# A graph-attention layer behind an attention layer: W's load by halves of its row blocks, and the neighbour sums in pairs of 64 columns

## The chip, the cores and the metric

The kernel runs on one core of a Trainium2 chip. The metric is the device time of one execution in microseconds; a kernel's time is the median over its runs. Engines: PE (matrix products), DVE (VectorE), ACT (ScalarE), POOL (GpSimd), SP (SyncE, which here only issues loads).

## What is computed

96 nodes with 1024 features, all in float32. A multi-head attention layer over a graph mask, then a graph-attention layer, each with a residual and a layer normalisation:

```
q = x @ wq.T + bq ; k = x @ wk.T + bk ; v = x @ wv.T + bv
q2 = heads(q @ wiq.T + biq) ; k2 = heads(k @ wik.T + bik) ; v2 = heads(v @ wiv.T + biv)
attn = softmax(q2 k2^T / 8 + mask)                # 16 heads of 64
x1 = layernorm(x + (attn v2) @ wo.T + bo)
h = x1 @ W ; al = h @ a_l ; ar = h @ a_r
e = exp(-leaky_relu(al[src] + ar[dst], 0.1))
h' = segment_sum(e * h[dst], src) / (segment_sum(e, src) + 1e-5)
out = layernorm(x1 + elu(h'))
```

## The kernel before

**Weights.** Seven 1024 x 1024 matrices come in 28 tiles of 256 output rows, 1 MB each, in the order wq (tiles 0 to 3), wk (4 to 7), wiq (8 to 11), wik (12 to 15), wv (16 to 19), wiv (20 to 23), wo (24 to 27). A tile lands in one of six `raw` slots; DVE transposes it in two halves in 32 x 32 blocks (`transpose_tile`, L623) into one of six `wt` slots; PE multiplies. A slot of `raw` is loaded again when its tile has been transposed; a slot of `wt` is written again when PE is done with its tile.

**Loads.** Each tile is split over two issuing queues: SP issues bands 0 and 1 (`EVEN_BANDS`), ACT bands 2 and 3. SP has nothing else to do and issues in order. ACT issues a tile where `LOADS_AT` puts it: behind the evacuation of tile t it issues the tiles `LOADS_AT[t]`, and what stands behind the issue on ACT waits until the queue has taken it. `load` (L317) appends a quarter of W (`gat_w`, 1 MB, into `gat_w_sb`/`w_cols`) behind each tile in `GAT_W_AFTER`, 14, 15, 16 and 17; quarter g is columns 256 g to 256 g + 255 of all rows (L315). So W is only of use when all four quarters are there.

**PE.** `column_products` (L901) handles tiles 0 to 19: even tiles in pairs of 64 columns (64 records in the profile, since each float32 product is two), odd ones with all 128 (32 records). Before tile t it waits until evacuation t - 2 has been done (`acc_read`). After tile 12 come the products that count edges (L954), which need POOL's `dst_val` and ACT's `place_dst` groups, after tile 16 the scores. `row_products` (L915) handles tiles 20 to 23 (wiv) and waits, every second k in tile 20, for the evacuations 16, 17, 18 and 19. Then, written out by hand: the transposes of the probabilities (L1017), `mix_heads` (L981), `transpose_mixed` (L989), `project` (L1005) for wo, `graph_products` (L1050), the transposes of y (L1088), `sum_neighbours` (L1067: eight products of 128 columns, x1 with attention), and `summed_products` (L1076).

**ACT.** For tiles 0 to 19: `evacuate` (L483, two per tile), then the loads of `LOADS_AT`, then at tiles 3 to 7 `place_dst` (L507 five times, L510), at tiles 16 and 17 `add_up`, at tile 18 `exps(0)` and `add_up`. Behind tile 19 follow the other `exps`, the rest of `add_up` and the evacuations of the mix.

**Products with a.** h @ a is computed as x1 @ (W a). W a needs 16 products of W's eight row chunks with the two halves of a: 14 on POOL (L433), each summed by ACT (`add_up`, L501), with two buffers between them, and two on DVE (L712, `products_with_a`). POOL waits for `gat_a_spread`, 2 (the two transposes at L761, at tiles 13 and 14) and for all four parts of W. Then POOL adds the eight row chunks up (`wsum`, L435 and L437). PE waits for the sums in front of L1050, and for `wsum` in front of L1058.

**DVE.** Between the transposes of tiles: `compare_keys` at 6 to 9, `read_edges` and `build_mask` at 15, `read_count` at 17, `mask_scores` (L676, L681) behind tiles 17 to 20, `invert_rowsums` (L748) at 24 and 25, `divide_mix(0)` (L723) and `evacuate_oT(0)` (L729) behind tile 25, then tiles 26 and 27.

Of the kernel before, what the change touches and what calls it, by code (L numbers as in the profile page):

```python
# [30 lines left out]
def build(nc, x, src, dst, edge_type_5, etw, wq, bq, wk, bk, wv, bv, wiq, biq, wik, bik, wiv, biv, wo, bo,  # L31
# [4 lines left out]
    N, F = x.shape  # L36
    P = 128
    KC = F // P
# [21 lines left out]
    TR = 256  # L60
# [4 lines left out]
    T_WQ, T_WK, T_WIQ, T_WIK, T_WV, T_WIV, T_WO = [TPM * m for m in range(7)]  # L65
    BANDED_OUT = (T_WQ, T_WK, T_WV, T_WO)

    GAT_W_AFTER = (14, 15, 16, 17)

    BANK_ORDER = (0, 2, 1, 3)  # L70

# [5 lines left out]
    HALVED_LOADS = 3  # L77

    LOADS_AT = {0: (5,), 1: (6,), 2: (7,), 3: (8, 9), 4: (10, 11), 5: (12,), 6: (13,), 7: (14,), 9: (15,), 10: (16,),
                12: (17,), 13: (18,), 14: (19,), 15: (20,), 16: (21, 22), 17: (23,), 18: (24,)}  # L80

    EVEN_BANDS, ODD_BANDS = (0, 1), (2, 3)

# [4 lines left out]
    with ctx:  # L88
# [221 lines left out]
        def load_gat_w(queue, g, bands):  # L310

            gw = gat_w.rearrange("(a k b) n -> a b k n", a=4, k=KC)
            cols = slice(TR * g, TR * g + TR)
            for a in bands:
                queue.dma_start(w_cols[32 * a:32 * a + 32, :, cols], gw[a, :, :, cols]).then_inc(gat_w_in[g], 16)  # L315

        def load(queue, tile, bands):  # L317

# [21 lines left out]
        def _(pool):  # L340
# [84 lines left out]
                                    .to_broadcast([EP, EC, N]), ALU.mult).then_inc(val_ready, 1)  # L425

            pool.wait_ge(gat_a_spread, 2)
            for g in range(4):
                pool.wait_ge(gat_w_in[g], 64)
            for turn, (k, side) in enumerate(POOL_SIDES):  # L430
                if turn >= 2:
                    pool.wait_ge(wa_ready, turn - 1)
                nc.gpsimd.tensor_tensor(wa_prod[:, turn % 2, :], w_cols[:, k, :], gat_a_all[:, side, :], ALU.mult  # L433
                                        ).then_inc(wa_prod_ready, 1)
            link(nc.gpsimd.tensor_tensor(wsum[:, :], w_cols[:, 0, 0:3 * P], w_cols[:, 1, 0:3 * P], ALU.add))  # L435
            for k in range(2, KC):
                ins = nc.gpsimd.tensor_tensor(wsum[:, :], wsum[:, :], w_cols[:, k, 0:3 * P], ALU.add)  # L437
                if k < KC - 1:
                    link(ins)
                else:  # L440
                    ins.then_inc(wsum_ready, 1)
# [6 lines left out]
        def _(act):  # L448
# [78 lines left out]
            for tile in range(T_WIV):  # L527
                evacuate(tile, tile)
                if tile == 2:
                    act.wait_ge(edge_psum, 1)  # L530
                    nc.scalar.activation(edge_cols[:, :, :], misc[3][0:EP, 0:4 * EC].rearrange(
                        "p (k c) -> p k c", k=4), ACT.Copy).then_inc(edge_cols_ready, 1)
                    nc.scalar.activation(gat_a_cols[:, :], misc[3][:, P:P + NA], ACT.Copy
                                         ).then_inc(gat_a_cols_ready, 1)
                for later_tile in LOADS_AT.get(tile, ()):
                    load(act, later_tile, ODD_BANDS)
                if tile == 3:
                    act.wait_ge(edge_cols_ready, 1)
                    act.wait_ge(pool_const, 1)
                for g in DST_GROUPS.get(tile, ()):  # L540
                    place_dst(g)
                if tile == 12:

                    act.wait_ge(etw_pre, 1)
                    link(nc.scalar.activation(etw_a[:, :], etw_a[:, :], ACT.Exp))
                    nc.scalar.activation(etw_a[:, :], etw_a[:, :], ACT.Ln, bias=1.0).then_inc(etw_ln, 1)
                if tile in (16, 17):
                    add_up((tile - 16,))
                if tile == 18:
                    exps(0)  # L550
                    add_up((2,))
            exps(2)
            load(act, T_WO + 1, ODD_BANDS)
            add_up((3,))
            exps(1)
            add_up((4,))
            exps(3)
            load(act, T_WO + 2, ODD_BANDS)
            add_up((5,))
            evacuate_probsT((0, 2))  # L560
            evacuate_v2(0)
            load(act, T_WO + 3, ODD_BANDS)
            add_up((6, 7, 8))
            evacuate_probsT((1, 3))
            add_up((9,))
            evacuate_v2(1)
            add_up(range(10, POOL_TURNS))
            act.wait_ge(mean_psum, 1)
            nc.scalar.activation(mean_rows[:, :], misc[1][:, 0:N], ACT.Copy).then_inc(mean_rows_ready, 1)
            act.wait_ge(rstd_ready, 1)  # L570
# [26 lines left out]
        def _(dve):  # L597
# [106 lines left out]
            def products_with_a(ks):  # L704

                dve.wait_ge(gat_a_spread, 2)
                for g in range(4):
                    dve.wait_ge(gat_w_in[g], 64)
                for i, k in enumerate(ks):
                    if i:  # L710
                        dve.wait_ge(wa_dve_ready, i)
# [38 lines left out]
            for tile in range(1, TILES):  # L750
                transpose_tile(tile)
                if tile == ETW_AT:
# [2 lines left out]
                                                   in1=etw_all[:, :], op0=ALU.mult, op1=ALU.min  # L755
                                                   ).then_inc(etw_pre, 1)
                    dve.wait_ge(xT_ready, 2)
                if tile in (13, 14):
                    side = tile - 13
                    dve.wait_ge(gat_a_cols_ready, 1)  # L760
                    nc.vector.transpose(gat_a_all[:, side, :].rearrange("p (m r) -> p m r", r=32),  # L761
                                        gat_a_cols[:, side * NA // 2:(side + 1) * NA // 2].rearrange(
# [93 lines left out]
        def _(pe):  # L856
# [205 lines left out]
            def sum_neighbours(half):  # L1062

                pe.wait_ge(x1_ready, half + 1)
                for k in range(4):
                    c = (4 * half + k) * P
                    last = nc.tensor.matmul(sums_banks[half][:, k * N:(k + 1) * N], x1_banded[:, c:c + P],  # L1067
                                            attention[:, :], start=True, stop=True)
                last.then_inc(sums_psum, 1)

            def summed_products(piece):
# [6 lines left out]
                last.then_inc(agg_psum, 1)  # L1078

            for g in range(4):  # L1080
                pe.wait_ge(gat_w_in[g], 64)
            pe.wait_ge(yT_ready, 4)
            pe.wait_ge(wa_ready, POOL_TURNS)
            pe.wait_ge(wa_dve_ready, 2 * KC - POOL_TURNS)
# [57 lines left out]
```

## Time and profile before

| | us |
|---|---|
| median of 3 runs | 146.01 (145.89 to 147.04) |
| the profiled execution | 146.3 |
| its span in the profile | 144.5 |
| PE busy | 128.6 (89% of the span) |
| DVE busy | 103.5 (72%) |
| POOL busy | 77.1 (53%) |
| ACT busy | 53.6 (37%) |

The span is measured inside one profiled execution, from its first to its last instruction; the device time has 1.8 us around it. Busy times overlap between engines. ACTq and SPq are the sequencers of ACT and SP: their rows show the time that the issue of a load takes, and an engine's own work can run beside its sequencer. The mean rate of the loads is 240 GB/s over the span.

### The profile page before, as it was taken

The numbers are of one execution on the slowest core, as the hardware profiler recorded it, in microseconds if no ns is written. First come the engines' busy times: TensorE is split into PE (matmuls) and PEld (weight loads), VectorE is DVE, ScalarE is ACT, GpSimd is POOL, SyncE is SP. The second block draws the span as 40 slices with busy tenths as digits, with TensorE's granted clock in tenths as the row PEclk, the third lists the DMA queues.
The fourth block names the chain that finished last, engine by engine and source line by source line (L and its number), as shares of the span: only waits on it lengthen the run. The fifth ranks groups of instructions, "written<-read, shape, count | busy, mean of one in ns | idle before, by whom it ended". The sixth has DMA issues, their size and how long they took to land.

```text
span 144.5 us, 3832 instructions
## 1 busy us (share of the span) xinstructions
PE 128.6 (89%) x1558; PEld 115.9 (80%) x1558; DVE 103.5 (72%) x205; ACT 53.6 (37%) x158; POOL 77.1 (53%) x76
## 2 busy tenths in 40 slices
PE   5779949999999699999999787999999999999920
PEld 5768939988899599999999785778789998887810
DVE  0367548799999999479384999987894765745462
ACT  3202120176870810212110469997774300153210
POOL 6998699999101370000009576699999993100010
PEclk9999995999999999999999999999999999999995
DMA  4999999999999999999999999999800000000003
GB/s 113 262 306 312 338 345 347 349 281 346 348 348 350 348 347 350 348 348 347 346 349 348 347 352 346 348 348 346 213 7 5 7 0 0 5 0 0 0 0 109
DMA packets 36178, 34.71 MB, mean 240 GB/s; under 512 B 2984, under 2 KB 35952, under 8 KB 36160
## 3 DMA queue, kind: packets, MB, share of 16 engines
q1 hardware_dynamic: 17920, 17.37, 39.5%
q10 hardware_dynamic: 17696, 16.98, 38.4%
q8 instruction: 12, 0.20, 0.6%
q0 software_dynamic: 544, 0.12, 0.5%
q14 instruction: 6, 0.05, 0.1%
HBM read 34.06 MB, written 0.39 MB: 238 GB/s over the span
## 4 chain that ended last, share of the span: by engine, by line
DMA 28%; PE 25%; issue 14%; DVE 11%; ACTq 10%; ACT 7%; POOLq 0%; POOL 0%; DVEq 0%
DMA raw<-in_L_gnn_wv 9%; DMA raw<-in_L_gnn_wik 9%; PE wide L915 9%; PE misc L1005 8%; DMA raw<-in_L_gnn_wq 8%; DVE wt L623 7%; ACTq L300 5%; ACTq L315 4%; PE acc L901 4%; ACT apart L507 3%; DMA x_nodes<-in_x 3%; PE acc L981 2%; PE acc L1050 1%; ACT late L510 1%; ACT kT L483 1%
## 5 line engine op out<-in xcount | busy, mean ns | idle before, releaser
L623 DVE STREAM_TRANSPOSE wt<-raw 128x1024 f32<-128x1024 f32 x56 | 66.0, 1220 | 17.5 <-DMA raw<-in_L_gnn_wq 6.8
L901 PE MATMUL acc<-xT,wt 128*64 128x96 f32 (+1 forms) x576 | 41.9, 262 | 4.6 <-DVE wt L623 4.6
L901 PEld LDWEIGHTS acc<-xT,wt 128*64 128x64 f32 (+1 forms) x576 | 39.7, 159 | 7.2 <-issue 5.0
L433 POOL TENSOR_TENSOR wa_prod<-gat_w_sb,gat_a_all 128x1024 f32<-128x1024 f32 x14 | 30.4, 2187 | 28.2 <-DMA gat_w_sb<-in_L_gnn_W 22.7
L501 ACT ACTIVATE wa_prod<-wa_prod 128x1024 f32<-128x1024 f32 x14 | 14.8, 1057 | 10.4 <-DVE wt L623 5.5
L915 PE MATMUL wide<-wt,vT 128*96 128x256 f32 x64 | 14.5, 380 | 1.0 <-DVE wt L623 1.0
L901 PE MATMUL acc<-qT,wt 128*64 128x96 f32 (+1 forms) x192 | 13.2, 258 | 1.4 <-ACT q2T L483 1.4
L901 PEld LDWEIGHTS acc<-qT,wt 128*64 128x64 f32 (+1 forms) x192 | 12.6, 155 | 1.9 <-ACT q2T L483 1.6
L915 PEld LDWEIGHTS wide<-wt,vT 128*96 128x96 f32 x64 | 10.1, 163 | 4.1 <-issue 1.1
L901 PE MATMUL acc<-kT,wt 128*64 128x96 f32 (+1 forms) x192 | 13.1, 257 | 0.0
L901 PEld LDWEIGHTS acc<-kT,wt 128*64 128x64 f32 (+1 forms) x192 | 12.7, 155 | 0.2
L445 POOL TENSOR_TENSOR small<-small 96x1 f32<-96x1 f32 x2 | 1.1, 566 | 19.1 <-DVE small L692 19.1
L1005 PE MATMUL misc<-qT,wt 128*64 128x96 f32 x256 | 11.3, 248 | 0.0
L1005 PEld LDWEIGHTS misc<-qT,wt 128*64 128x64 f32 x256 | 10.7, 137 | 0.6 <-issue 0.4
L507 ACT ACTIVATE apart<-node_ids,edge_cols 128x96 f32<-128x96 f32 x25 | 7.2, 364 | 8.7 <-issue 7.1
L437 POOL TENSOR_TENSOR wsum<-wsum,gat_w_sb 128x384 f32<-128x384 f32 x6 | 7.3, 1220 | 0.5
L634 DVE SCALAR_TENSOR_TENSOR scratch<-misc,edge_cols,later 128x128 f32<-128x128 f32 x25 | 7.0, 343 | 0.0
L483 ACT ACTIVATE qT<-acc,biasT 128x96 f32<-128x96 f32 x8 | 2.3, 337 | 11.3 <-PE acc L901 11.3
L417 POOL TENSOR_SCALAR probs<-probs 128x2400 bf16<-128x2400 bf16 x1 | 6.3, 6300 | 0.1
L423 POOL TENSOR_TENSOR late<-late,edge_work 128x2400 bf16<-128x2400 bf16 x1 | 4.2, 4212 | 3.4 <-ACT late L510 3.4
L492 ACT ACTIVATE probs<-probs,small 96x96 f32<-96x96 f32 x16 | 5.8, 373 | 0.5 <-DVE small L681 0.5
L1050 PE MATMUL acc<-gat_w_sb,vT 128*96 128x256 f32 (+1 forms) x32 | 5.9, 330 | 0.0
(170 smaller groups left out, 158.9 us busy)
## 6 DMA issues: line engine op xcount, KB each, us to landing
raw<-in_L_gnn_wk SPq DMA_DIRECT2D x8, 256.0 KB, 12.7
raw<-in_L_gnn_wk ACTq DMA_DIRECT2D x8, 256.0 KB, 12.0
raw<-in_L_gnn_wiq SPq DMA_DIRECT2D x8, 256.0 KB, 12.3
raw<-in_L_gnn_wiq ACTq DMA_DIRECT2D x8, 256.0 KB, 10.8
raw<-in_L_gnn_wik SPq DMA_DIRECT2D x8, 256.0 KB, 11.0
raw<-in_L_gnn_wik ACTq DMA_DIRECT2D x8, 256.0 KB, 11.4
gat_w_sb<-in_L_gnn_W SPq DMA_DIRECT2D x8, 256.0 KB, 11.8
gat_w_sb<-in_L_gnn_W ACTq DMA_DIRECT2D x8, 256.0 KB, 12.7
```

Source lines behind the costliest of these rows:

```text
L300: queue.dma_start(to, rows[:, :, 256 * a:256 * a + 256]).then_inc(raw_in[slot], 16)
L417: nc.gpsimd.tensor_scalar(src_hot, src_hot, 0.0, None, ALU.is_equal).then_inc(src_hot_ready, 1)
L433: nc.gpsimd.tensor_tensor(wa_prod[:, turn % 2, :], w_cols[:, k, :], gat_a_all[:, side, :], ALU.mult).then_inc(wa_prod_ready, 1)
L437: ins = nc.gpsimd.tensor_tensor(wsum[:, :], wsum[:, :], w_cols[:, k, 0:3 * P], ALU.add)
L501: nc.scalar.activation(wa_prod[:, turn % 2, :], wa_prod[:, turn % 2, :], ACT.Copy, accum_out=wa[:, k, side:side + 1]).then_inc(wa_ready, 1)
L507: last = nc.scalar.activation(apart[:, j, :], node_ids[:, :], ACT.Square, scale=-1.0, bias=edge_cols[:, 1, DG * g + j:DG * g + j + 1])
L623: nc.vector.transpose(o, i).then_inc(wt_ready, 1)
L634: last = nc.vector.scalar_tensor_tensor(out=junk[0:EP, at + j * EP:at + (j + 1) * EP], in0=misc[g % 4][0:EP, j * EP:(j + 1) * EP], scalar= ...
L901: last = nc.tensor.matmul(acc[turn % 2][c:c + cols, j * N:(j + 1) * N], wt[:, slot, at:at + cols], rhs[:, k, :], start=(k == 0), stop=(k = ...
L915: last = nc.tensor.matmul(wide[t // 2][0:N, (t % 2) * TR:(t % 2 + 1) * TR], vT[:, k, :], wt[:, slot, k * TR:(k + 1) * TR], start=(i == 0), ...
L1005: last = nc.tensor.matmul(misc[2 + t // 2][c:c + PROJECT_COLS, i * N:(i + 1) * N], wt[:, tile % NWT, at:at + PROJECT_COLS], oT[:, k, :], s ...
L1050: last = nc.tensor.matmul(acc[part][0:N, 0:cols.stop - cols.start], yT[:, k, :], gat_w_sb[:, k, cols], start=(k == 0), stop=(k == KC - 1))
```

## The change

W is now cut in four blocks of the same size another way: block g is rows' chunks k 0 to 3 (g = 0, 1) or 4 to 7 (g = 2, 3), and columns 0 to 511 or 512 to 1023. Blocks 0 and 1, the first half of the row chunks, go behind tiles 12 and 13, blocks 2 and 3 behind 23 and 24. A block is loaded in four pieces of 128 KB per queue where it was two of 256 KB. ACT issues tiles 17 to 21 behind the evacuations 11 to 15, one earlier each than before; 22 stays behind 16, 23 behind 17 and 24 behind 18. POOL does the eight products of chunks 0 to 3 and their part of `wsum` first, waits for blocks 2 and 3, and does the rest. ACT's `add_up` moves: turns 0 to 4 behind tiles 13 to 17, 5 behind 18, and so on. The transposes of a move to tiles 10 and 11. `sum_neighbours` takes each product of 128 columns as a pair of 64.

```diff
--- before.py
+++ after.py
@@ -65,7 +65,7 @@
     T_WQ, T_WK, T_WIQ, T_WIK, T_WV, T_WIV, T_WO = [TPM * m for m in range(7)]
     BANDED_OUT = (T_WQ, T_WK, T_WV, T_WO)
 
-    GAT_W_AFTER = (14, 15, 16, 17)
+    GAT_W_AFTER = (12, 13, 23, 24)
 
     BANK_ORDER = (0, 2, 1, 3)
 
@@ -77,7 +77,7 @@
     HALVED_LOADS = 3
 
     LOADS_AT = {0: (5,), 1: (6,), 2: (7,), 3: (8, 9), 4: (10, 11), 5: (12,), 6: (13,), 7: (14,), 9: (15,), 10: (16,),
-                12: (17,), 13: (18,), 14: (19,), 15: (20,), 16: (21, 22), 17: (23,), 18: (24,)}
+                11: (17,), 12: (18,), 13: (19,), 14: (20,), 15: (21,), 16: (22,), 17: (23,), 18: (24,)}
 
     EVEN_BANDS, ODD_BANDS = (0, 1), (2, 3)
 
@@ -310,9 +310,12 @@
         def load_gat_w(queue, g, bands):
 
             gw = gat_w.rearrange("(a k b) n -> a b k n", a=4, k=KC)
-            cols = slice(TR * g, TR * g + TR)
-            for a in bands:
-                queue.dma_start(w_cols[32 * a:32 * a + 32, :, cols], gw[a, :, :, cols]).then_inc(gat_w_in[g], 16)
+            ks = slice(KC // 2 * (g // 2), KC // 2 * (g // 2) + KC // 2)
+            for q in range(2 * (g % 2), 2 * (g % 2) + 2):
+                cols = slice(TR * q, TR * q + TR)
+                for a in bands:
+                    queue.dma_start(w_cols[32 * a:32 * a + 32, ks, cols], gw[a, :, ks, cols]
+                                    ).then_inc(gat_w_in[g], 16)
 
         def load(queue, tile, bands):
 
@@ -425,15 +428,25 @@
                                     .to_broadcast([EP, EC, N]), ALU.mult).then_inc(val_ready, 1)
 
             pool.wait_ge(gat_a_spread, 2)
-            for g in range(4):
-                pool.wait_ge(gat_w_in[g], 64)
-            for turn, (k, side) in enumerate(POOL_SIDES):
-                if turn >= 2:
-                    pool.wait_ge(wa_ready, turn - 1)
-                nc.gpsimd.tensor_tensor(wa_prod[:, turn % 2, :], w_cols[:, k, :], gat_a_all[:, side, :], ALU.mult
-                                        ).then_inc(wa_prod_ready, 1)
+            def products(turns):
+
+                for turn in turns:
+                    k, side = POOL_SIDES[turn]
+                    if turn >= 2:
+                        pool.wait_ge(wa_ready, turn - 1)
+                    nc.gpsimd.tensor_tensor(wa_prod[:, turn % 2, :], w_cols[:, k, :], gat_a_all[:, side, :], ALU.mult
+                                            ).then_inc(wa_prod_ready, 1)
+
+            for g in range(2):
+                pool.wait_ge(gat_w_in[g], 128)
+            products(range(0, KC))
             link(nc.gpsimd.tensor_tensor(wsum[:, :], w_cols[:, 0, 0:3 * P], w_cols[:, 1, 0:3 * P], ALU.add))
-            for k in range(2, KC):
+            for k in range(2, KC // 2):
+                link(nc.gpsimd.tensor_tensor(wsum[:, :], wsum[:, :], w_cols[:, k, 0:3 * P], ALU.add))
+            for g in range(2, 4):
+                pool.wait_ge(gat_w_in[g], 128)
+            products(range(KC, POOL_TURNS))
+            for k in range(KC // 2, KC):
                 ins = nc.gpsimd.tensor_tensor(wsum[:, :], wsum[:, :], w_cols[:, k, 0:3 * P], ALU.add)
                 if k < KC - 1:
                     link(ins)
@@ -544,27 +557,26 @@
                     act.wait_ge(etw_pre, 1)
                     link(nc.scalar.activation(etw_a[:, :], etw_a[:, :], ACT.Exp))
                     nc.scalar.activation(etw_a[:, :], etw_a[:, :], ACT.Ln, bias=1.0).then_inc(etw_ln, 1)
-                if tile in (16, 17):
-                    add_up((tile - 16,))
+                if 13 <= tile < 18:
+                    add_up((tile - 13,))
                 if tile == 18:
                     exps(0)
-                    add_up((2,))
+                    add_up((5,))
             exps(2)
             load(act, T_WO + 1, ODD_BANDS)
-            add_up((3,))
+            add_up((6,))
             exps(1)
-            add_up((4,))
+            add_up((7,))
             exps(3)
             load(act, T_WO + 2, ODD_BANDS)
-            add_up((5,))
             evacuate_probsT((0, 2))
             evacuate_v2(0)
             load(act, T_WO + 3, ODD_BANDS)
-            add_up((6, 7, 8))
+            add_up((8, 9))
             evacuate_probsT((1, 3))
-            add_up((9,))
+            add_up((10,))
             evacuate_v2(1)
-            add_up(range(10, POOL_TURNS))
+            add_up(range(11, POOL_TURNS))
             act.wait_ge(mean_psum, 1)
             nc.scalar.activation(mean_rows[:, :], misc[1][:, 0:N], ACT.Copy).then_inc(mean_rows_ready, 1)
             act.wait_ge(rstd_ready, 1)
@@ -705,7 +717,7 @@
 
                 dve.wait_ge(gat_a_spread, 2)
                 for g in range(4):
-                    dve.wait_ge(gat_w_in[g], 64)
+                    dve.wait_ge(gat_w_in[g], 128)
                 for i, k in enumerate(ks):
                     if i:
                         dve.wait_ge(wa_dve_ready, i)
@@ -755,8 +767,8 @@
                                                    in1=etw_all[:, :], op0=ALU.mult, op1=ALU.min
                                                    ).then_inc(etw_pre, 1)
                     dve.wait_ge(xT_ready, 2)
-                if tile in (13, 14):
-                    side = tile - 13
+                if tile in (10, 11):
+                    side = tile - 10
                     dve.wait_ge(gat_a_cols_ready, 1)
                     nc.vector.transpose(gat_a_all[:, side, :].rearrange("p (m r) -> p m r", r=32),
                                         gat_a_cols[:, side * NA // 2:(side + 1) * NA // 2].rearrange(
@@ -1064,8 +1076,10 @@
                 pe.wait_ge(x1_ready, half + 1)
                 for k in range(4):
                     c = (4 * half + k) * P
-                    last = nc.tensor.matmul(sums_banks[half][:, k * N:(k + 1) * N], x1_banded[:, c:c + P],
-                                            attention[:, :], start=True, stop=True)
+                    for u in range(0, P, PROJECT_COLS):
+                        last = nc.tensor.matmul(sums_banks[half][u:u + PROJECT_COLS, k * N:(k + 1) * N],
+                                                x1_banded[:, c + u:c + u + PROJECT_COLS],
+                                                attention[:, :], start=True, stop=True)
                 last.then_inc(sums_psum, 1)
 
             def summed_products(piece):
@@ -1078,7 +1092,7 @@
                 last.then_inc(agg_psum, 1)
 
             for g in range(4):
-                pe.wait_ge(gat_w_in[g], 64)
+                pe.wait_ge(gat_w_in[g], 128)
             pe.wait_ge(yT_ready, 4)
             pe.wait_ge(wa_ready, POOL_TURNS)
             pe.wait_ge(wa_dve_ready, 2 * KC - POOL_TURNS)
```

## Rows read from the trace of the kernel before

**Rows 1.** The page: share of the DMA engines and their rate in 40 slices.

```profile
DMA  4999999999999999999999999999800000000003
GB/s 113 262 306 312 338 345 347 349 281 346 348 348 350 348 347 350 348 348 347 346 349 348 347 352 346 348 348 346 213 7 5 7 0 0 5 0 0 0 0 109
```

**Rows 2.** The chain that ended last, in order of time: start us, us, what.

```profile
21.51 5.42 PE acc L901 x32
...
103.57 0.55 PE misc L989 x4
...
118.91 1.90 PE acc L1050 x8
```

**Rows 3.** The timeline of DVE: start us, us, engine line op, [idle before <-releaser].

```profile
60.93 2.37 DVE L623 STREAM_TRANSPOSE wt<-raw 128x1024 f32<-128x1024 f32 x2 [2.10 <-DMA raw<-in_L_gnn_wik]
...
78.92 2.37 DVE L623 STREAM_TRANSPOSE wt<-raw 128x1024 f32<-128x1024 f32 x2 [2.05 <-DMA raw<-in_L_gnn_wv]
...
96.89 2.37 DVE L623 STREAM_TRANSPOSE wt<-raw 128x1024 f32<-128x1024 f32 x2 [0.60 <-DMA raw<-in_L_gnn_wo]
...
100.28 2.37 DVE L623 STREAM_TRANSPOSE wt<-raw 128x1024 f32<-128x1024 f32 x2 [0.94 <-DVE small L748]
```

**Rows 4.** The timeline of ACT and its issuing queue ACTq, several stretches, 1 to 89 us.

```profile
1.25 3.83 ACTq L307 DMA_DIRECT2D raw<-in_L_gnn_wq  x8
...
39.38 1.22 ACTq L300 DMA_DIRECT2D raw<-in_L_gnn_wik  x1
...
43.62 3.30 ACTq L315 DMA_DIRECT2D gat_w_sb<-in_L_gnn_W  x2
...
49.07 0.34 ACT L483 ACTIVATE q2T<-acc,biasT 128x96 f32<-128x96 f32 x1
...
86.09 0.38 ACT L492 ACTIVATE probs<-probs,small 96x96 f32<-96x96 f32 x1 [0.52 <-DVE small L681]
...
87.54 1.04 ACT L501 ACTIVATE wa_prod<-wa_prod 128x1024 f32<-128x1024 f32 x1
...
88.58 0.55 ACT L483 ACTIVATE vT<-acc,biasT 128x96 f32<-128x96 f32 x2
```

**Rows 5.** The timeline of PE, 20 to 50 us and from there to 89.

```profile
30.17 3.81 PE L901 MATMUL acc<-xT,wt 128*128 128x96 f32 x32
...
34.45 2.86 PE L901 MATMUL acc<-xT,wt 128*64 128x96 f32 x64
...
41.68 6.60 PE L901 MATMUL acc<-qT,wt 128*64 128x96 f32 x96
...
49.70 6.60 PE L901 MATMUL acc<-qT,wt 128*64 128x96 f32 x96 [1.42 <-ACT q2T L483]
...
80.31 2.86 PE L901 MATMUL acc<-xT,wt 128*64 128x96 f32 x64 [0.73 <-DVE wt L623]
83.81 3.78 PE L901 MATMUL acc<-xT,wt 128*128 128x96 f32 x32 [0.63 <-DVE wt L623]
88.54 7.12 PE L915 MATMUL wide<-wt,vT 128*96 128x256 f32 x32 [0.95 <-DVE wt L623]
```

**Rows 6.** Windows of the span: engines' busy time and records, PEclk, DMA share, GB/s.

```profile
18.00:20.00 2.00, 1.53 (x29) 1.22 (x23) 0.00 (x0) 0.94 (x4) 1.85 (x3) 1.00 1.10 345
20.00:22.00 2.00, 0.49 (x3) 0.52 (x4) 1.88 (x2) 0.00 (x0) 2.00 (x1) 0.91 1.10 347
22.00:24.00 2.00, 2.00 (x11) 2.00 (x11) 1.34 (x2) 0.00 (x0) 1.99 (x1) 0.50 1.10 346
...
141.00:142.00 1.00, 0.00 (x0) 0.00 (x0) 0.78 (x2) 0.00 (x0) 0.00 (x0) 0.55 0.00 0
```

**Rows 7.** The timeline of POOL, and of PE in the tail.

```profile
94.16 17.78 POOL L433 TENSOR_TENSOR wa_prod<-gat_w_sb,gat_a_all 128x1024 f32<-128x1024 f32 x8 [0.48 <-ACT wa_prod L501]
...
126.86 2.00 PE L1067 MATMUL misc<-attention,scratch 96*128 96x96 f32 x16
128.70 0.81 PE L1115 MATMUL wide<-late,attention 96*96 96x384 f32 x2
```

## Prediction, made before the changed kernel was run

> **What bounds the kernel now.** I read the page's slices first [rows 1]. The sixteen DMA engines are nine or ten tenths busy from the second slice to the twenty-eighth, some 101 us, from the fifth slice on at 338 to 352 GB/s (one slice of 281); afterwards they are all but silent. A tile of 1.05 MB therefore takes 3.0 us to arrive. The transposes of DVE show it [rows 3]: tile 18 starts at 78.92 us after a wait for its load, tile 24 at 96.89, six tiles and 17.97 us later. Up to about 100 us the loads pace the kernel.
>
> The chain of waits [rows 2] says where loads hand over to compute. PE's transposes of the mix (L989, 103.57) follow `divide_mix(0)`, which follows on DVE the transpose of tile 25 (both halves, 100.28 to 102.65 [rows 3]). Tile 25 arrives 3 us after 24, so at 100 us: this is a gate. PE has no gap in front of L989 either: it comes from tile 20 (88.54 [rows 5]) without one, so the gate and PE are level, and a delay of either moves the end one for one. PE works without a gap from there to 118.9 (L1050), and the graph part is a fixed sequence.
>
> The third view is PE's timeline [rows 5]. PE runs without a gap from tile 10 (49.70) to the end of tile 17 (80.31 less a wait of 0.73, 79.6), then waits 0.73, 0.63 and 0.95 us for transposes before tiles 18, 19 and 20. Those 2.3 us are all the slack PE has before the gate. In front of tile 10 it waited 1.42 us for ACT.
>
> The fourth view explains that wait: ACT's own queue [rows 4]. It issues half of each load, and an issue holds it while its queue is full. Block 0 of W (43.62) held ACT 3.30 us, until 46.92. Only then came `place_dst(4)`, 2.15 us up to 49.07, where tile 8 was evacuated, whose products had ended at 44.5 (41.68 + 2.86 [rows 5]). How early an issue can end follows from the arrivals. Tile 15 lands at 60.93, W block 0, just in front of it, at 57.9, tile 13, two places earlier, at 51.9. Their issues ended at 46.92 and 40.60 (39.38 + 1.22), 11.0 and 11.3 us ahead. A place in the queue thus has its earliest issue, whatever fills it.
>
> **The change, part by part.** *Bytes and places.* W stays 4 blocks of 1.05 MB in pieces of 1 KB. The queue's order becomes 12, W0, 13, W1, 14 to 23, W2, 24, W3, 25. Tiles 14 and 15 come later by 6 and 3 us, 17 to 23 earlier by 3 to 6, and tile 25 is in the same place with the same bytes ahead. So the gate at 100.28 stays, and the loads can give nothing. This excludes a gain much beyond that of the sums below.
>
> *ACT at tiles 5 to 7.* LOADS_AT sends 12 behind evacuation 5 and 13 behind 6. W0 takes the place that tile 13 had: its issue ends at 40.6, not at 36.9. Then `place_dst(2)`, 2.15 us, and evacuation 6 (0.55) ends at 43.3. Then tile 13, and W1 in the place that W0 had: to 46.92. `place_dst(3)` ends at 49.07, evacuation 7 at 49.65. PE's column products need two evacuated buffers back: tile 8 waits for evacuation 6, tile 9 for 7, tile 10 for 8. Tile 8 starts at 43.35 (was 41.68), takes 2.86 as the tile of 64 records at 34.45 [rows 5], and ends at 46.2. Tile 9 starts at 49.7, having started at 44.5 before, and PE has stood 3.5 us. It takes 3.8 (the tile of 32 records at 30.17). Tile 14's issue (to 49.9), `place_dst(4)` and evacuation 8 (52.6) are in time, for Pool's values of the edges too: they end by 57, PE asks for them at 64. Tile 10 starts at 53.5, 3.8 us late at full clock. If W's 128 KB pieces cost no more than 256 KB ones this is exact; ACT's eight unblocked pieces of 128 KB took 0.48 us each [rows 4], so blocked ones may add up to some 0.5 us.
>
> *The clock.* The granted clock fell from 1.0 (2.4 GHz) to 0.5 (1.2 GHz) by 22 us, after PE had worked 1.53 us of 18 to 20 and stood 1.98 us behind that [rows 6] (0.49 of 20 to 22). It fell again in 141 to 142, with PE idle. The 1.42 us in front of tile 10 did not lower it. The new stop of 3.5 us, with another of 1.75 us just before it, is on the side of the falls. The tile at 21.51 took 5.42 us for 32 records [rows 2], its kin at 30.17 took 3.81: the price is 1.6 us. Bounds are 0 and 3.2 (two such tiles); I take 1.6. The Trainium skill, page TensorE: Matmul & The Clock Gate, Part 1, holds that the half rate is the default and that only activity releases the full one. By that rule a long stop costs a slow stretch, and the trace's fall at 22 us agrees; by a clock that never falls the sum would be 1.6 us smaller.
>
> *SP's queue* has nothing but loads and needs no engine. It issues sixteen pieces of W instead of eight, in the same places, and its waits for a free raw slot are met: tile 22 needs 16 transposed (73.4 below) and has its place 11 us ahead of 85.
>
> *From tile 10 to tile 20.* Tile 10 starts at 53.5 + 1.6 = 55.1, 5.4 late. DVE is not late: the tiles 14 to 17 are transposed by 63.3, 66.2, 73.4 and 75.7, PE wants them at 67, 71, 75 and 81. From 17 on DVE has scores to mask (1.2 us a tile), which wait for PE now: the first at 80.6, then 3.5 us a tile (2.37 for the transpose), tile 20 transposed at 91.2. PE reaches tile 20 at 55.1 + 29.9 + 2.9 + 3.8 = 91.7, against 88.54. The old 2.3 us of waits are used up: 3.1 late.
>
> *ACT at tiles 17 to 19.* The sums `add_up(0)` to `(4)` behind tiles 13 to 17 take 1.05 us of ACT each and its evacuations are then waiting for PE, so they are free. Behind evacuation 17 (85.0) ACT issues tile 23 and W2, eight pieces, behind 18 tile 24 and W3, six. Its queue has run nearly empty, so I take 0.48 us each and not the blocked 1.4 us for 256 KB: to 88.9 and, with `add_up(4)` on the engine meanwhile, to 91.9. Then `exps(0)` 1.45 (86.09 to 87.54), `add_up(5)` 1.05 and evacuation 19 0.55 [rows 4], done at 95.0. `row_products` of tile 20 wants that at its seventh k of eight, 91.7 + 2.7 = 94.4. PE waits 0.6 us more (0 to 3, the top with 0.7 us a piece, half of a blocked one of 256 KB). At L989 PE is 3.7 us late.
>
> *Products with a, and wsum.* Pool starts at 57.9 and not behind W3 at 76. Its eight first products and four rows of wsum are done before W3 lands, at 97 to 99. Six products of 2.2 us (eight took 17.78 [rows 7]) end by 112.5, the last sum by 113.8, wsum by 118. PE asks for the sums at 118.8 and for wsum 6 us later, both 3 us later still in the new kernel: hidden, by 5 us. Moving the two transposes of a (1.2 us each) to tiles 10 and 11 lies under DVE's waits for tiles 13 and 14.
>
> *The tail.* `sum_neighbours` runs 16 records in 126.86 to 128.70, 1.84 us to the next matmul [rows 7]. A tile in pairs of 64 takes 2.86 against 3.81: 1.84 x 2.86 / 3.81 = 1.38, a gain of 0.45 us. PE has no wait behind it, so it reaches the end. Bounds 0 and 0.9 (half). The Trainium skill, page TensorEngine Tiling (Array Packing), Key Properties, says that a change of tiling mode drains the engine, which speaks against the pairs; by it a few tenths would go back. From tile 8 (pairs) to 9 (all columns) the trace shows no gap: 6.60 us for the two [rows 5], less than 2.86 + 3.81.
>
> **Sum.** Late at the gate 3.1 + 0.6 = 3.7, less 0.45: +3.25 us. The profiled execution took 146.3 (span 144.5, 1.8 around it), 0.3 above the median of 146.01. So the profile would show a span of 147.8, and the median comes to 146.0 + 3.3 = 149.3.
>
> **Rivals.** (a) *The clock stays up.* The same delays without the 1.6 us: +1.65, 147.7. For it: tile 8 works 2.86 us between the two stops. Against it: the fall by 22 us, behind a stop of 1.98.
> (b) *The stall of ACT doesn't reach the gate.* If the queue takes W0 and W1 early (tile 12's issue was hardly held), evacuations 6 and 7 are in time. Then PE comes early to L989, and the gate of tile 25 holds it: only the sums remain, 145.6. Against it: 3.30 us at 43.62. It decides if W1 is issued 3 us earlier than I say.
> (c) *ACT's fourteen pieces behind 17 and 18 run at 0.7 us or more.* Evacuation 19 comes 2 to 3 us later still: 151.8 or more. For it: a full queue. Against it: ACT's queue is to be empty by then, as tile 22 is served by 85.
> (d) *Faster by over 1%, the other side.* PE's delay absorbed and tile 25 landing over 1 us earlier: only if the DMA queues moved more than 350 GB/s, beyond the 352 of the best slice [rows 1]. It decides from 0.9 us earlier on; with the gate 1.25 earlier and PE with it, 146.0 - 1.25 - 0.45 = 144.3.
>
> A difference of 1%, 1.5 us, is about what a measurement of this kernel can tell from none.
>
> **Chances.** Forecast with the clock's fall 0.38; (a) 0.2; (b) 0.24; (c) 0.12; (d) 0.06. (a) is split about the bound of 1.5 us, 0.09 slower and 0.11 within. Faster 0.06, within 0.35, slower 0.59. The range leaves out (d) and (c): from 145.3 (rival (b) with 0.7 for the sums) to 150.6 (1.3 more for dearer small pieces and evacuation 19). The forecast's own range is 148.6 to 150.6.
>
> **What would show it.** ACT's queue: W0 ending near 40.6 and W1 near 46.9, evacuation 7 near 49.1. PE: a stop of over 3 us in front of tile 9, the granted clock at 0.5 within 50 to 55, no waits for DVE before 18 to 20, L989 near 107.3, and `sum_neighbours` in 1.4 us. If L989 stands at 103.6, rival (b) is right. If PE waits in the middle of tile 20 by more than 1 us, (c). A wait at L1050 for Pool or ACT would show the late half of W uncovered. ACT issues tile 23 at 85, as tile 22 is served, so the loads may run dry there for 2 us; PE comes 3.7 us late to the gate and hides it, and what is beyond 3.7 would be added.

## The result, and the profile after

| | before | changed |
|---|---|---|
| median, us | 145.95 | 155.91 (155.05 to 156.65, 4 runs) |
| ratio | 1 | 1.0665 (95%: 1.0588 to 1.0743) |
| span of the profiled execution, us | 144.5 | 154.3 |
| its device time, us | 146.3 | 156.02 |

The changed kernel is slower by 6.7%, some 10 us. Medians here and below are over all runs of a kernel; ratios leave disturbed executions out, so where the two differ the ratio counts.

The page's clock and loads in 40 slices of 3.86 us:

```profile
PEclk9999995999978699999999999879999999999995
DMA  4999999999999999999999999999800000000003
GB/s 127 282 297 298 341 347 346 349 278 348 349 346 345 350 345 279 340 346 349 228 237 303 336 267 343 350 338 244 167 9 0 4 6 0 0 4 0 0 0 102
```

Against [rows 1] the rate has holes: 279 GB/s in slice 16, 228 and 237 in slices 20 and 21, 267 in slice 24, 244 in 28. The loads end some 7 us later. The clock is down in slices 12 to 14 and again in 26 and 27. Before, it was down only in the seventh, at 22 us, and in the last; in these two it is down now, too.

The timeline of PE:

```profile
44.83 4.26 PE L913 MATMUL acc<-qT,wt 128*64 128x96 f32 x64 [2.46 <-ACT kT L496]
51.00 11.97 PE L913 MATMUL acc<-qT,wt 128*128 128x96 f32 x128 [1.90 <-ACT kT L496]
...
80.92 1.60 PE L981 MATMUL misc<-k2T,q2T 64*96 64x96 f32 x32
...
97.58 6.24 PE L927 MATMUL wide<-wt,vT 128*96 128x256 f32 x20 [1.97 <-ACT vT L496]
...
113.54 0.55 PE L1001 MATMUL misc<-ident,late 96*128 96x96 f32 x4 [1.85 <-DVE late L735]
...
128.81 1.97 PE L1062 MATMUL acc<-gat_w_sb,vT 128*96 128x256 f32 x8
...
136.89 1.54 PE L1080 MATMUL misc<-attention,scratch 96*64 96x96 f32 x32
138.36 0.89 PE L1129 MATMUL wide<-late,attention 96*96 96x384 f32 x2
```

Tile 8 starts after a wait of 2.46 us, tiles 9 to 11 (128 records at 51.00) after 1.90, both for ACT's `kT`, which is evacuations 6 and 7. Tile 8 alone takes 4.26 where it took 2.86, the 128 records 11.97 where full clock gives 3.8 + 2.9 + 3.8 = 10.5. L989 (now L1001) starts at 113.54, against 103.57 [rows 2]: 9.97 us late. From there to the end of the span it is 40.8 us (before 40.9). All of the loss lies ahead of this gate.

The timeline of ACT and its issuing queue (L317 is W, L300 and L296 are tiles, L496 evacuations):

```profile
37.77 4.24 ACTq L317 DMA_DIRECT2D gat_w_sb<-in_L_gnn_W  x4
...
44.16 0.34 ACT L496 ACTIVATE kT<-acc,biasT 128x96 f32<-128x96 f32 x1
...
45.03 3.20 ACTq L317 DMA_DIRECT2D gat_w_sb<-in_L_gnn_W  x4
...
50.38 0.34 ACT L496 ACTIVATE kT<-acc,biasT 128x96 f32<-128x96 f32 x1
...
56.48 0.34 ACT L496 ACTIVATE q2T<-acc,biasT 128x96 f32<-128x96 f32 x1 [1.83 <-PE acc L913]
...
86.30 0.34 ACT L496 ACTIVATE vT<-acc,biasT 128x96 f32<-128x96 f32 x1 [1.42 <-PE acc L913]
...
88.11 3.10 ACTq L317 DMA_DIRECT2D gat_w_sb<-in_L_gnn_W  x4
...
91.37 1.13 ACTq L300 DMA_DIRECT2D raw<-in_L_gnn_wo  x2
...
93.03 1.42 ACTq L317 DMA_DIRECT2D gat_w_sb<-in_L_gnn_W  x3
...
96.08 0.88 ACTq L300 DMA_DIRECT2D raw<-in_L_gnn_wo  x2
...
96.98 0.55 ACT L496 ACTIVATE vT<-acc,biasT 128x96 f32<-128x96 f32 x2
```

W0 holds ACT 4.24 us (to 42.01), W1 3.20 (to 48.23), evacuations 6 and 7 follow at 44.16 and 50.38. That is the predicted stall. Tile 25 is issued at 96.08, where in the kernel before it went out at 87.7.

The gate itself, in DVE's timeline (the scores behind tile 17 at 81.95, tiles 24 and 25):

```profile
81.95 0.75 DVE L688 SCALAR_TENSOR_TENSOR probs<-misc,mask 96x96 f32<-96x96 f32 x4 [4.83 <-PE misc L981]
...
101.78 2.37 DVE L635 STREAM_TRANSPOSE wt<-raw 128x1024 f32<-128x1024 f32 x2 [1.23 <-DMA raw<-in_L_gnn_wo]
...
110.25 2.37 DVE L635 STREAM_TRANSPOSE wt<-raw 128x1024 f32<-128x1024 f32 x2 [6.02 <-issue]
```

Tile 25 starts at 110.25 and not at 100.28 [rows 3]: 9.97 us late, the same as L989 and the same as the end. PE waited 1.85 us for it at L989, so PE's own delay was 8.1 us and the load's was 10. The issue of tile 25 on ACT and how long its pieces took to land:

```profile
L300 ACTq DMA_DIRECT2D raw<-in_L_gnn_wo x2: 372/420/469, 96.1 to 96.5; - x2
...
DMA to landing us min/median/max: 10.1/11.9/13.7
```

The last of them was issued at 96.5 and took 13.7 us: 110.2, when DVE starts. The load was late, not DVE or its slot.

SP's queue was not full throughout either. What SP waited for (us in total, times, the longest) in front of the loads of wiv (L296) and of the other matrices (L300), in the changed kernel:

```profile
SPq L300 <- DVE wt L635: 12.4, 8, 5.1
SPq L296 <- DVE wt L635: 8.0, 4, 3.7
```

and in front of those of wiv before:

```profile
SPq L296 <- DVE wt L623: 0.7, 1, 0.7
```

A tile can be issued only when DVE has emptied its `raw` slot. SP issues tile 22 at 74.6 us, when tile 16 has been transposed (72.20 + 2.37), and tile 24 at 85.6, behind tile 18 (83.20 + 2.36). By the packets of the trace, ACT's queue moved 0.28 MB and SP's 0.60 in 72 to 75 us, then 0.29 and 0.36 in 75 to 78, and 0.47 and 0.24 in 78 to 81. With both full it is 0.52 each. So ACT's queue ran low first, and SP's, which had moved more meanwhile, had then nothing to move until a slot came free.

### The profile page after: what moved, and what is told of

It reads as the page before. It is cut to its first block, busy times and chain, and to the rows that moved or that the text cites. A ratio compares the mean times of both kernels' runs of the same rounds, so it can differ in the third digit from the quotient of the medians.

```text
span 154.3 us, 3881 instructions
## 1 busy us (share of the span) xinstructions
PE 134.4 (87%) x1574; PEld 120.3 (78%) x1574; DVE 103.0 (67%) x205; ACT 54.2 (35%) x158; POOL 74.9 (49%) x76
## 4 chain that ended last, share of the span: by engine, by line
PE 39%; issue 16%; DMA 15%; ACTq 13%; ACT 10%; DVE 4%; POOLq 0%; POOL 0%; DVEq 0%
PE acc L913 24%; ACTq L317 8%; DMA raw<-in_L_gnn_wq 7%; PE misc L1017 7%; DMA raw<-in_L_gnn_wo 5%; ACT apart L520 4%; ACTq L300 3%; DMA x_nodes<-in_x 3%; DVE wt L635 2%; ACT late L523 2%; ACT kT L496 1%; PE wide L966 1%; PE acc L1062 1%; PE wide L927 1%; ACT probs L505 1%
## 5 line engine op out<-in xcount | busy, mean ns | idle before, releaser
L913 PE MATMUL acc<-qT,wt 128*64 128x96 f32 (+1 forms) x192 | 16.2, 292 | 4.4 <-ACT kT L496 4.4
L913 PEld LDWEIGHTS acc<-qT,wt 128*64 128x64 f32 (+1 forms) x192 | 15.7, 185 | 4.9 <-ACT kT L496 4.7
L927 PE MATMUL wide<-wt,vT 128*96 128x256 f32 x64 | 16.5, 413 | 2.0 <-ACT vT L496 2.0
L927 PEld LDWEIGHTS wide<-wt,vT 128*96 128x96 f32 x64 | 11.0, 178 | 6.1 <-ACT vT L496 2.4
L1017 PE MATMUL misc<-qT,wt 128*64 128x96 f32 x256 | 11.3, 248 | 0.0
L1017 PEld LDWEIGHTS misc<-qT,wt 128*64 128x64 f32 x256 | 10.7, 137 | 0.6 <-issue 0.4
L496 ACT ACTIVATE qT<-acc,biasT 128x96 f32<-128x96 f32 x8 | 2.3, 337 | 11.6 <-PE acc L913 11.6
L688 DVE SCALAR_TENSOR_TENSOR probs<-misc,mask 96x96 f32<-96x96 f32 x16 | 2.9, 235 | 4.8 <-PE misc L981 4.8
```

What stands on the lines that cost most here:

```text
L913: last = nc.tensor.matmul(acc[turn % 2][c:c + cols, j * N:(j + 1) * N], wt[:, slot, at:at + cols], rhs[:, k, :], start=(k == 0), stop=(k = ...
L927: last = nc.tensor.matmul(wide[t // 2][0:N, (t % 2) * TR:(t % 2 + 1) * TR], vT[:, k, :], wt[:, slot, k * TR:(k + 1) * TR], start=(i == 0), ...
L1017: last = nc.tensor.matmul(misc[2 + t // 2][c:c + PROJECT_COLS, i * N:(i + 1) * N], wt[:, tile % NWT, at:at + PROJECT_COLS], oT[:, k, :], s ...
```

## The experiments

**Each place of W alone.** The changed kernel with one line edited. `early_old` puts the first two blocks back where they were (shown), `late_old` the last two (12, 13, 16, 17), `both_old` all four (14 to 17).

```diff
-    GAT_W_AFTER = (12, 13, 23, 24)
+    GAT_W_AFTER = (14, 15, 23, 24)
```

> The changed kernel, with its blocks of W behind tiles 14, 15, 23 and 24: the early two in the places of before. Theory E (the early blocks behind 12 and 13 hold ACT in front of evacuations 6 and 7, PE stops and slows, ACT then issues its loads late and tile 25 lands late): nearly all of the 10 us goes, 145.5 to 148 us. Theory L (the fourteen pieces behind 23 and 24 on ACT, and SP's wait for a raw slot, make tile 25 late): 153 to 156 us.

> The changed kernel, with its blocks of W behind tiles 12, 13, 16 and 17: the late two in the places of before, the early two as changed. Theory E: still 152 to 156 us. Theory L: 146 to 149 us.

> The changed kernel, with all four blocks of W behind tiles 14 to 17, as before; what is left of the change is the cut into halves of the rows, the order on POOL and ACT, the earlier loads behind evacuations 11 to 15, and the pairs. Theory E: 145 to 147 us. Theory L: 145 to 147 us too. If it is over 148, the order of sums and loads on ACT costs by itself, and neither place explains it.

| W behind | median, us | ratio to before (95%) |
|---|---|---|
| 14, 15, 16, 17 (both_old) | 145.72 | 0.9976 (0.9962 to 0.9989) |
| 12, 13, 16, 17 (late_old) | 149.57 | 1.0226 (1.0204 to 1.0247) |
| 14, 15, 23, 24 (early_old) | 151.46 | 1.0338 (1.0291 to 1.0384) |
| 12, 13, 23, 24 (the change) | 155.91 | 1.0665 (1.0588 to 1.0743) |

Each of the two theories (E, the early blocks, and L, the late ones) explains a part, and neither the whole. By ratios and 146 us, the early blocks cost 2.5%, 3.7 us; the late ones 3.6%, 5.3 us; together 6.9%, 10.1 us, 1.1 more than their sum. At the gate the two add up less well: L1001 starts 3.0 us late in early_old, 3.7 in late_old and 10.0 in the change. What else the change does (halves of the rows, the order on POOL and ACT, earlier loads behind evacuations 11 to 15, the pairs) costs nothing: both_old is 0.24% under before, and the pairs alone are 0.22% under it (sums_only, below).

What the early blocks do shows in late_old. The timeline of PE:

```profile
42.88 2.86 PE L913 MATMUL acc<-qT,wt 128*64 128x96 f32 x64 [2.22 <-ACT kT L496]
49.04 13.43 PE L913 MATMUL acc<-qT,wt 128*128 128x96 f32 x128 [3.30 <-ACT kT L496]
```

And its windows (the column behind POOL is the granted clock):

```profile
45.00:48.00 3.00, 0.75 (x19) 0.56 (x14) 3.00 (x7) 1.66 (x6) 0.53 (x2) 1.00 1.12 349
48.00:51.00 3.00, 1.96 (x9) 1.96 (x10) 3.00 (x3) 2.63 (x9) 0.00 (x0) 0.62 1.08 347
51.00:54.00 3.00, 3.00 (x16) 3.00 (x16) 3.00 (x4) 0.94 (x3) 2.49 (x1) 0.50 1.10 345
54.00:57.00 3.00, 3.00 (x38) 2.91 (x39) 2.98 (x3) 0.57 (x2) 1.72 (x2) 0.74 1.10 348
```

PE stops 2.22 and 3.30 us for evacuations 6 and 7. It works 0.75 us of 45 to 48, and the clock is at 0.50 from 49 to 55. The 128 records take 13.43 us, 3.0 more than at full clock.

What the late blocks do shows in early_old. The windows, with the loads' rate in the last column:

```profile
75.00:78.00 3.00, 3.00 (x46) 2.91 (x43) 2.68 (x9) 0.76 (x3) 1.14 (x1) 1.00 1.10 348
78.00:81.00 3.00, 3.00 (x44) 2.91 (x45) 2.96 (x8) 1.30 (x4) 2.00 (x1) 1.00 1.11 332
81.00:84.00 3.00, 3.00 (x55) 2.88 (x52) 2.96 (x8) 0.00 (x0) 0.00 (x0) 1.00 1.13 283
84.00:87.00 3.00, 2.99 (x25) 2.77 (x25) 2.97 (x8) 1.61 (x4) 0.80 (x1) 1.00 1.12 251
87.00:90.00 3.00, 2.35 (x11) 1.47 (x9) 3.00 (x4) 1.45 (x9) 1.56 (x1) 1.00 1.11 345
```

The timeline of PE in tile 20:

```profile
91.64 4.56 PE L927 MATMUL wide<-wt,vT 128*96 128x256 f32 x20 [2.29 <-ACT vT L496]
```

The timeline of DVE at tile 25:

```profile
103.32 2.37 DVE L635 STREAM_TRANSPOSE wt<-raw 128x1024 f32<-128x1024 f32 x2 [4.96 <-issue]
```

From 78 to 87 the loads fall to 332, 283 and 251 GB/s, although PE is still on time. Counted by queue, SP's moved 0.53, 0.60 and 0.48 MB in these three windows, ACT's 0.46, 0.24 and 0.27 (in 84 to 87 that is 90 GB/s, and not the 47 of an expectation below). ACT's queue had run dry, and SP's took over only 0.08 MB of it. Tile 25 starts at 103.32 on DVE, 3 us late, and PE waits 2.29 us in the middle of tile 20 for evacuation 19 (ACT's `vT`), which stands behind W3's pieces. The gate and what follows it:

```profile
106.61 0.55 PE L1001 MATMUL misc<-ident,late 96*128 96x96 f32 x4 [2.55 <-DVE late L735]
107.00 2.91 PE L927 MATMUL wide<-wt,vT 128*96 128x256 f32 x8
```

```profile
108.00:111.00 3.00, 3.00 (x19) 2.00 (x19) 3.00 (x3) 1.06 (x2) 2.56 (x2) 0.50 0.00 0
```

PE waits another 2.55 us at the gate, so its stop in tile 20 is hidden in this trace: the load decides. And the clock falls behind that wait. The eight records of L927 take 2.91 us where the changed kernel has 1.89, the 32 of L1017 behind them 2.15 and not 1.54. So of the late loss of 5.3 us some 3.0 are tile 25's and 1.6 the slow clock behind the gate.

**The pairs alone**, on the kernel before.

```diff
-                    last = nc.tensor.matmul(sums_banks[half][:, k * N:(k + 1) * N], x1_banded[:, c:c + P],
-                                            attention[:, :], start=True, stop=True)
+                    for u in range(0, P, PROJECT_COLS):
+                        last = nc.tensor.matmul(sums_banks[half][u:u + PROJECT_COLS, k * N:(k + 1) * N],
+                                                x1_banded[:, c + u:c + u + PROJECT_COLS],
+                                                attention[:, :], start=True, stop=True)
```

> The kernel before, with only the neighbour sums in pairs of 64 columns. Both theories: 0.2 to 0.45 us faster than before, a ratio of 0.997 to 0.999; the changed kernel's trace has 0.22 us less from L1123 to L1090 than before. If the pairs cost a drain, no gain or a small loss.

145.74 us, ratio 0.9978 (0.9963 to 0.9993): a gain of 0.3 us. In the changed kernel's timeline above, the records run from 136.89 to 138.36, 1.47 us where they took 1.84 [rows 7]. This version, both_old and act_places (below) are the fastest of the study, by a quarter of a per cent; between them nothing can be told.

**ACT's halves of W0 and W1 at their old places**, SP's at the new ones, on late_old.

```diff
+    ACT_W_AFTER = (14, 15, 16, 17)
...
-            if tile in GAT_W_AFTER:
-                load_gat_w(queue, GAT_W_AFTER.index(tile), bands)
+            places = GAT_W_AFTER if bands == EVEN_BANDS else ACT_W_AFTER
+            if tile in places:
+                load_gat_w(queue, places.index(tile), bands)
```

> late_old (12, 13, 16, 17), but ACT issues its halves of W0 and W1 behind 14 and 15 while SP keeps 12 and 13. Theory E1 (it is the issue on ACT in front of evacuations 6 and 7 that costs, not the order of arrival): PE has no stop over 1.5 us in front of tiles 8 and 9, 145.5 to 147 us. If the early place costs by its order of arrival, 149 to 150 us as late_old.

145.84 us, ratio 0.9975 (0.9951 to 1.0). PE's longest stop in front of tiles 8 to 10 is 1.34 us. The early loss is the issue on ACT in front of evacuations 6 and 7, wholly. SP's halves of W0 and W1 keep the early places of late_old here and cost nothing; ACT's halves went back in the order of arrival, too, with their issue.

**PE kept busy in its two stops**, on late_old, with idle products of the identity.

```diff
+    FILL = {8: 9, 9: 14}
...
+                    for _ in range(FILL.get(tile, 0)):
+                        nc.tensor.matmul(wide[1][:, 0:P], ident[:, :], ident[:, :], start=True, stop=True)
                     pe.wait_ge(acc_read, turn - 1)
```

> late_old (12, 13, 16, 17) with idle products of the identity on PE, 9 in front of tile 8 and 14 in front of tile 9, about as long as PE's stops of 2.2 and 3.3 us there. They compute nothing that is used. If the clock's fall is worth its 3 us (128 records took 13.43 us at 49.04, where 3.8 + 2.9 + 3.8 is 10.5): granted clock 1.00 from 48 to 57 and 146.3 to 147.5 us. If PE's delay is hidden by the loads anyway: 149 to 150 us.

146.33 us, ratio 1.0002 (0.9987 to 1.0016) against late_old's 1.0226. The same windows:

```profile
45.00:48.00 3.00, 3.00 (x27) 3.00 (x28) 3.00 (x4) 2.34 (x8) 0.54 (x2) 1.00 1.10 345
48.00:51.00 3.00, 2.98 (x27) 2.79 (x27) 3.00 (x4) 2.60 (x10) 0.17 (x1) 1.00 1.10 346
51.00:54.00 3.00, 3.00 (x57) 2.91 (x57) 3.00 (x4) 0.86 (x4) 3.00 (x1) 1.00 1.11 343
```

The clock stays at 1.00. The evacuations still come late, and the kernel is as fast as before: of the early loss of 3.7 us the clock's fall is 3.3. The stops by themselves cost the other 0.4 (1.0002 against both_old's 0.9976); the rest of them is taken up by PE's slack.

**Loads of tiles 22 to 24 one evacuation earlier on ACT**, on early_old.

```diff
-                11: (17,), 12: (18,), 13: (19,), 14: (20,), 15: (21,), 16: (22,), 17: (23,), 18: (24,)}
+                11: (17,), 12: (18,), 13: (19,), 14: (20,), 15: (21, 22), 16: (23,), 17: (24,)}
```

> early_old (blocks of W behind 14, 15, 23, 24) with ACT issuing tile 22 behind evacuation 15, 23 behind 16 and 24 behind 17, each one evacuation earlier, and with 23 and 24 W2 and W3. Theory D (behind 17 the queue of ACT has run dry: in early_old it moved 47 GB/s from 84 to 87 us, and tile 25 waits for what was lost): the dip goes, tile 25 starts on DVE by 101 instead of 103.3, 147 to 149 us. Theory P (the fourteen pieces take ACT's time in front of evacuation 19, wherever they are): 150.5 to 152 us, as early_old.

146.38 us, ratio 1.0005 (0.9989 to 1.0021), against 1.0338. The late loss goes with this edit. It brings W2 and W3 forward with their tiles, too, and the run alone does not part the dry queue from those. The one profile is of the slowest of its four executions, 149.92 us: both queues move their 0.5 MB in 81 to 84 and 84 to 87, so the dip is gone there, but it has another (220 GB/s) in slice 20, PE still waits 1.75 us in tile 20, and tile 25 starts at 104.14. That it starts by 101 in an execution of 146.4, as expected, no trace shows. Theory P as I wrote it, that the pieces cost wherever they stand, falls.

**Mends on the whole change.** First ACT's halves at the old early places with the earlier issues; then, with the places of W untouched, each mend and both.

> The changed kernel (W behind 12, 13, 23, 24 on SP) with ACT's halves of W0 and W1 behind 14 and 15, and tiles 22, 23, 24 issued one evacuation earlier on ACT: both mends together. By theories E1 and D: 146.5 to 149 us, near late_ahead. By the others: 153 to 156 us.

> The changed kernel, its places of W untouched (12, 13, 23, 24), with ACT issuing tiles 22, 23 and 24 (W2 and W3 with them) one evacuation earlier. If the early and the late loss are apart and add: 155.9 less the 5.1 us that this gave in late_ahead, 150 to 152 us. If PE's delay by the early blocks keeps ACT's queue dry all the same: over 153 us.

> The changed kernel with the idle products on PE in front of tiles 8 (10) and 9 (14), unused in the result. If the losses add: 155.9 less 3.2, 152 to 153.5 us, granted clock 1.00 from 42 to 60. If the dry queue takes back what PE gains: 154.5 to 156 us.

> The changed kernel with both mends, the idle products and the earlier issues. If the two causes are the whole: 146 to 148 us. If a third one is left, over 149 us.

| on the change | median, us | ratio (95%) |
|---|---|---|
| ACT's W0, W1 behind 14, 15, and 22 to 24 earlier (both_fixed) | 148.0 | 1.0102 (1.0058 to 1.0145) |
| 22 to 24 earlier (all_ahead) | 153.21 | 1.0269 (1.0179 to 1.0359) |
| idle products (all_warm) | 154.66 | 1.0456 (1.0348 to 1.0565) |
| both (all_both) | 149.31 | 1.0208 (1.0159 to 1.0256) |

The idle products are 10 and 14 in front of tiles 8 and 9. both_fixed lies where it was expected, with 1% of loss left. all_ahead's times spread from 149.3 to 156.0 us, two of the four as slow as the change itself: that it helps is likely, and no more. all_warm gives back 2.1%, 3 us, as in late_old, though its interval is wide. all_both misses its 146 to 148: a loss of 2% stays. That called for one more run.

```diff
-                ... 9: (15,), 10: (16,),
-                11: (17,), 12: (18,), 13: (19,), 14: (20,), 15: (21, 22), 16: (23,), 17: (24,)}
+                ... 9: (15,), 10: (16, 17),
+                11: (18,), 12: (19,), 13: (20,), 14: (21,), 15: (22,), 16: (23,), 17: (24,)}
```

> all_both (149.3 us), with ACT issuing every tile from 17 on one evacuation earlier and not only 22 to 24. If what all_both still loses is the same thing at an earlier place, ACT's queue running dry behind tiles 18 and 19 (slice 20 of its page moves 212 GB/s), then 146.3 to 147.5 us and no slice under 330 GB/s from 60 to 90 us. If it is a third cause (evacuation 19, or the order on POOL): 149 us or more.

146.27 us, ratio 1.0022 (0.9991 to 1.0053). The page:

```profile
PEclk9999996999999999999999999999999999999995
DMA  4999999999999999999999999999800000000003
GB/s 121 268 305 315 341 347 346 347 296 346 349 347 345 349 346 349 349 346 351 346 348 338 347 328 347 342 338 312 211 12 0 7 0 5 0 0 0 5 0 108
```

DVE's timeline at tile 25:

```profile
100.65 2.37 DVE L636 STREAM_TRANSPOSE wt<-raw 128x1024 f32<-128x1024 f32 x2 [0.67 <-DVE small L761]
```

The slices 16 to 21 are back at 346 to 351 GB/s. Behind them some still dip, the 24th to 328 (two below what I had set as the bound up to 90 us), the 28th to 312. Tile 25 is at 100.65, 0.4 us from where it was before. With all of W at its new places, ACT issuing each tile from 17 on one evacuation earlier and the clock held up, the kernel is level with the one before. Against both_old (0.9976) it is 0.5% slower, 0.7 us, of which the stops are 0.4 in early_warm. No third cause of any size is left. The earlier issues from 17 on without the idle products were not run.

## Why the prediction was wrong

The sign and the first mechanism held; the size did not: 149.3 was forecast, with 150.6 as the upper end, and 155.9 was measured. By its own steps:

- *The stall of ACT at tiles 5 to 7*: right in kind and near in size. W0's issue ended at 42.0 and W1's at 48.2, where 40.6 and 46.9 were written; the profiled run was 0.6 us behind the one of before already at the evacuation of tile 2 (27.59 and 26.96), ahead of anything changed, and pieces of 128 KB may be the rest. PE stood 2.46 and 1.90 us, not 1.75 and 3.5.
- *The clock*: right in kind and short in number. I priced one slow stretch at 1.6 us. The changed kernel has three new ones (in tile 8, in tiles 9 to 11, and at 99 to 103 us, after a stop of 1.97 us in tile 20). In late_old, which has the early blocks alone, it is 3.0 us on PE and 3.3 us of the end, the bound of 3.2 that I had named and not taken.
- *The early part as a whole*: 3.1 us forecast, 3.7 measured, but that it is near is in part luck. The forecast was 1.5 us of stops beyond PE's slack and 1.6 of clock; measured are 0.4 and 3.3.
- *"So the gate at 100.28 stays, and the loads can give nothing"*: this is the step that failed. It holds for a queue that never runs dry. Tile 25 has the same place in the queue and the same bytes ahead, but started at 110.25. In the old order W's quarters stood between tiles 14 and 18, so that the tiles behind them had later places, and an issue tied to PE's progress came in time. With W2 and W3 behind 23 and 24 the tiles 18 to 23 have places 6 us earlier, while ACT can issue them only behind an evacuation, and DVE needs 3.5 us a tile there against 3.0 for a load. ACT's queue ran dry, most of what it missed was lost, and tile 25 and its issue came later by the sum. Forecast for what ACT does behind tile 17 were 0.6 us; measured are 5.3 with the late blocks alone and 1.1 more together with the early ones.
- *SP's queue* "needs no engine" and its waits for a free slot "are met": not so. DVE had tile 16 transposed at 74.6 us, near the 73.4 written, but SP's queue was then already short: it moved 0.36 and 0.24 MB in the next two windows. With W2 and W3 behind 23 and 24 SP, too, has to issue tiles 20 to 24 earlier for their places than DVE frees their slots. That SP's shortage follows from ACT's issues shows in all_both and all_both2, which differ in ACT's issues alone. In all_both ACT's queue moves 0.09 MB and SP's 0.52 in 72 to 75 us, then 0.49 and 0.40 in 75 to 78; in all_both2 all four are 0.51 or 0.52.
- *The last paragraph* had the loads running dry behind tile 22 for 2 us, hidden by PE's 3.7. I looked at the queue at tile 23 only, took a tile that is "served by 85" and issued at 85 as nearly in time, and did not follow the same question through tiles 15 to 22. The holes at 60 to 63 and 73 to 81 us were there.
- *ACT at tiles 17 to 19*: 0.6 us forecast, 1.97 us on PE in the changed kernel, 2.29 in early_old. Evacuation 17 began at 86.30, where 85.0 was written, and of the fourteen pieces thirteen took 0.63 us or less, near the 0.48 taken, and one of W2 took 1.61. Evacuation 19 ended at 97.5 and not 95.0. This stop did not set the end: PE waited another 1.85 us at the gate, and 2.55 in early_old.
- *Products with a and wsum*: hidden, as forecast. The last sum began at 119.97, PE asked at 128.81.
- *The tail*: 0.37 us at `sum_neighbours` in the trace, 0.3 us in the runs (0.1 to 0.5 by the interval), 0.45 forecast.
- Rival (a) fell, as the clock did go down; (b) fell, since W0 and W1 held ACT as forecast; (c) named the place of PE's stop, which is over its mark of 1 us, but the load's delay hid it; (d) fell.

What stays open: the excess of both parts over their sum, 1.1 us at the end and 3.2 at the gate, was not taken apart, and no run moves evacuation 19 alone; that its wait is hidden is read from the traces. That the late loss lies in ACT's issues is shown by late_ahead and all_both2; the picture of the six microseconds is argued from the order of the places. Which queue ran short first in the change is read from one trace.

## What to carry to other kernels

A place in a queue fixes when a load lands only while the queue is never empty. When big transfers are moved from between others, ask for each of the others when its issue can happen, what that issue waits for, and whether it is still as far ahead of its new place as the queue takes to work off. Ask it of every queue, also of one whose issuer does nothing else: it waits for free slots. And a short stop of PE should be priced with the slow clock that follows it: here the early stops themselves cost 0.4 us and the clock 3.3, and the wait at early_old's gate brought 1.6 us more of slow clock behind it.

## What the runs showed of the hardware that was not expected

One queue's idle time is made up by the other only in small part. The windows of the changed kernel, with the loads' rate last:

```profile
60.00:63.00 3.00, 3.00 (x29) 2.91 (x30) 0.38 (x1) 0.00 (x0) 2.84 (x2) 1.00 1.12 255
...
75.00:78.00 3.00, 3.00 (x29) 3.00 (x28) 2.12 (x4) 1.17 (x3) 1.74 (x2) 1.00 1.13 218
78.00:81.00 3.00, 3.00 (x68) 2.79 (x68) 0.00 (x0) 1.51 (x3) 1.87 (x1) 1.00 1.13 236
...
108.00:111.00 3.00, 3.00 (x25) 2.54 (x25) 0.75 (x1) 2.01 (x3) 3.00 (x3) 1.00 0.98 185
```

With both queues full the rate is 344 to 350 GB/s. At 60 to 63 us ACT's queue moved 0.30 MB and SP's 0.47, by the packets of the trace, where a full one beside the other moves 0.52. The most that SP's moved beside a short one of ACT is 0.60 (200 GB/s, 72 to 75 us). From 75 to 81 both were short. In all_both ACT's moved only 0.09 MB in 72 to 75 us, and SP's no more than 0.52 beside it. At 105 to 108 ACT's moved 0.63 MB beside 0.09; at 108 to 111 only ACT's had work left, and the rate is 185 with the engines at a share of 0.98. A queue alone, or nearly so, moved 173 to 210 GB/s, little more than the half that it has beside the other.

A tile issued into an ACT queue that held little more than the tile ahead of it still took long to land. Tile 23's four pieces of 128 KB, from the issue at 86 to 88 us:

```profile
L296 ACTq DMA_DIRECT2D raw<-in_L_gnn_wiv x4: 317/452/459, 86.3 to 87.6; - x4
...
DMA to landing us min/median/max: 6.5/7.1/8.0
```

A median of 7.1 us, where the two 256 KB pieces at 96.1 took 10.1 and 13.7. An issue "just in time" by the places is thus 7 us late or more.
